# Four raw buffers for the routed weights, and accumulating transfers for the routed sums with a last stage that only copies

**Profile.** One profiled execution on the slowest core, in us unless ns is written; L12 is line 12 of the kernel. 1 busy time (PEld: TensorE's weight loads), 2 busy tenths in 40 slices (PEclk: granted clock), 3 DMA queues, 4 the chain that ended last, 5 costly groups with the idle time before them and its releaser, 6 DMA issues. The chain is left out here.

```text
span 1489.4 us, 28946 instructions
## 1 busy us (share of the span) xinstructions
PE 1214.1 (82%) x8222; PEld 913.3 (61%) x8223; DVE 863.7 (58%) x1869; ACT 553.5 (37%) x928; POOL 668.8 (45%) x679
## 2 busy tenths in 40 slices
PE   0363699999999999879877786999999999999300
PEld 0353689889988988646655554666666666666100
DVE  1374688888888888427655562444444444444355
ACT  2232355445445444113232221344444444444100
POOL 1355877777777777100466520222222222221475
PEclk9886899999999999999998898999999999999755
DMA  4242355455465453322544441222222222222599
GB/s 112 75 110 69 86 170 156 138 171 152 139 172 158 141 167 115 107 95 67 125 140 127 119 132 56 71 82 81 85 85 85 85 85 85 82 81 77 187 380 357
DMA packets 96843, 186.25 MB, mean 125 GB/s; under 512 B 13315, under 2 KB 21649, under 8 KB 96800
## 3 DMA queue, kind: packets, MB, share of 16 engines
q1 hardware_dynamic: 82640, 145.58, 32.1%
q0 software_dynamic: 14160, 40.13, 8.5%
HBM read 124.54 MB, written 61.12 MB: 125 GB/s over the span
## 5 line engine op out<-in xcount | busy, mean ns | idle before, releaser
L1357 PE MATMUL e_ps_gu<-gu_hi,e_xT 128*128 x1152 | 283.0, 315 | 0.0
L804 PE MATMUL a_ps_y<-a_kv_hi,a_toep_hi 128*128 128x288 f32 x640 | 205.4, 321 | 55.4 <-issue 48.5
L745 POOL TENSOR_TENSOR a_halves<-a_prods 128x512 f32<-128x512 f32 x128 | 163.2, 1287 | 71.3 <-DVE a_quarters L1007 47.0
L804 PE MATMUL a_ps_y<-a_kv_lo,a_toep_hi 128*128 128x288 f32 x640 | 194.1, 303 | 0.0
L804 PE MATMUL a_ps_y<-a_kv_hi,a_toep_lo 128*128 128x288 f32 x640 | 193.6, 302 | 0.0
L733 POOL TENSOR_TENSOR a_kv_lo<-a_kv,a_kv_hi 128x2304 fp32r<-128x2304 f32 x32 | 166.3, 5196 | 46.1 <-ACT a_kv_hi L886 36.7
L1357 PE MATMUL e_ps_gu<-gu_lo,e_xT 128*128 x576 | 181.1, 314 | 0.0
L1332 POOL COPY e_row_at<-slot_row 128x1 uint32 x72 | 26.8, 372 | 315.2 <-PE e_ps_x L1349 285.4
L804 PEld LDWEIGHTS a_ps_y<-a_kv_hi,a_toep_hi 128*128 128x128 f32 x640 | 125.9, 197 | 59.1 <-issue 57.7
L1357 PEld LDWEIGHTS e_ps_gu<-gu_hi,e_xT 128*128 128x128 f16 x1152 | 113.2, 98 | 53.3 <-issue 0.4
L1449 DVE SCALAR_TENSOR_TENSOR e_hid<-e_ps_gu,scales,e_gated 128x352 f32<-128x352 f32 x72 | 42.0, 583 | 173.6 <-PE e_ps_gu L1357 173.6
(11 more groups left out here) (200 smaller groups left out, 2906.6 us busy)
## 6 DMA issues: line engine op xcount, KB each, us to landing
y_sorted<-e_y SPq DMA_DIRECT2D x72, 256.0 KB, 2.0
a_c_in<-in_ctx SPq DMA_DIRECT2D x32, 256.0 KB, 4.0
a_x_in<-in_x SPq DMA_DIRECT2D x32, 256.0 KB, 4.1
a_toep_hi<-kpad SPq DMA_DIRECT2D x32, 256.0 KB, 3.6
a_toep_lo<-kpad SPq DMA_DIRECT2D x32, 256.0 KB, 4.3
a_x_again<-in_x SPq DMA_DIRECT2D x32, 256.0 KB, 3.5
x_rows<-a_x SPq DMA_DIRECT2D x32, 256.0 KB, 4.2
xn_rows<-a_xn SPq DMA_DIRECT2D x32, 256.0 KB, 4.2
```

Source lines behind the costliest of these rows:

```text
L745: pool.tensor_tensor(halves[:, lb, :, :].rearrange("p s (b j) -> p s b j", j=HD), pr[:, 0:FULL], pr[:, FULL:HD], ALU.add).then_inc(halves_ ...
L804: mm = pe.matmul(out, w[:, u, t], m[:, u, r, :].rearrange("p b n -> p (b n)"), start=(ib == 0 and k == 0), stop=(ib == lb and k == 2))
L1357: mm = pe.matmul(out, xT[:, u, a, kb, :], b[:, bass.ds(e, 1), kb, k * F:(k + 1) * F].rearrange("p a f -> p (a f)"), start=(kb == 0 and n = ...
```

**Timings so far.**

| what | before |
| --- | --- |
| time, median of 3 runs | 1488.57 us (1488.0 to 1491.4) |
| the profiled execution: its own time, its span | 1491.16 us, 1489.4 us |
| TensorE busy | 1214.1 us (82%) |
| VectorE, ScalarE, GpSimd busy | 863.7, 553.5, 668.8 us |
| 860 to 880 us (window): TensorE, VectorE busy of 20 us | 15.63, 13.08 us |
| 900 to 910 us (window, no weight pieces left): TensorE busy of 10 us | 10.00 us |
| 950 to 1000 us (routed tiles): TensorE, GpSimd busy of 50 us | 50.00, 10.86 us |
| 1420 to 1490 us (last stage): TensorE, GpSimd busy of 70 us | 0.00, 46.05 us |
| 1420 to 1490 us: share of the 16 DMA engines, GB/s | 0.98, 368 |

**Reference program.**

```python
h = layernorm(x)                        # 4096 tokens of 512
scores = softmax(h @ gate_w)            # 8 experts
topk_w, topk_idx = top_k(scores, 2)
comb = zeros((T, 8)).at[arange(T)[:, None], topk_idx].add(topk_w)
g = silu(einsum('td,edh->teh', h, w_gate)) * einsum('td,edh->teh', h, w_up)   # 352 wide
routed = einsum('teh,ehd,te->td', g, w_down, comb)
shared = silu(h @ sw_gate) * (h @ sw_up) @ sw_down
out = x + routed + shared               # all float32
```

**Patch.** In the window there are four raw buffers: two of their own and two that lie in the room of the last two experts' down parts (`down_hi`, `down_lo`), which the first 18 pieces use in turn of four; the last six use the first two, and they begin in two of every three steps. In `routed_tiles` the weight of a row is multiplied into its scale, and the result of a tile isn't stored in sorted order but added to its rows of `x2_dram` by an indirect transfer with an addition, one transfer after the other; empty rows go to 128 rows past the end, zeroed beforehand. The last stage copies `x2_dram` to the output, from DRAM to DRAM, by 16 transfers on two queues. The results of the routing that are needed only in the window share their room with the new tables of weights and rows.

```diff
-    def __init__(self, nc, ctx, s, sources, parts, scales, piece_at, tag, slots=1, plain_down=False):
+    def __init__(self, nc, ctx, s, sources, parts, scales, piece_at, tag, own, more=(), slot_of=None, plain_down=False):
...
-        self.piece_at, self.slots, self.plain_down = piece_at, slots, plain_down
+        self.piece_at, self.plain_down = piece_at, plain_down
+        slots = own + len(more)
+        self.slot_of = slot_of or (lambda n: n % slots)
...
     def loads_until(self, n):
-        return 16 * sum(2 if m % 3 == 2 else 1 for m in range(n + 1) if m % self.slots == n % self.slots)
+        return 16 * sum(2 if m % 3 == 2 else 1 for m in range(n + 1) if self.slot_of(m) == self.slot_of(n))
     def load(self, eng, step):
         for e, kind, n, m in self.pieces("load", step):
-            if n >= self.slots:
-                eng.wait_ge(self.lo_done, n - self.slots + 1)
-            for (raw, _, _), src in zip(self.views(kind, e, n % self.slots), self.sources(kind, e)):
+            i = self.slot_of(n)
+            before = [m for m in range(n) if self.slot_of(m) == i]
+            if before:
+                eng.wait_ge(self.lo_done, before[-1] + 1)
+            for (raw, _, _), src in zip(self.views(kind, e, i), self.sources(kind, e)):
...
-                eng.dma_start(raw, src).then_inc(self.loaded[n % self.slots], 16)
+                eng.dma_start(raw, src).then_inc(self.loaded[i], 16)
...
+            for k in range(LB):
+                sp.dma_start(x2_dram[s["TOKENS"]:s["TOKENS"] + P, k * P:(k + 1) * P], zero[:, 0:P]).then_inc(filled, 16)
...
-        begins = lambda n: 2 * n if n < 4 else n + 4
+        LATE = 3 * (E - 2)
+        begins = lambda n: 2 * n if n < 4 else n + 4 if n < LATE else n + 4 + (n - LATE) // 2
...
-        split = SplitPieces(nc, c, s, *routed_w, piece_at, "w_w_", slots=2)
+        raw_too = [a[:, E - 2:E, :, :].rearrange("p e c l -> p (e c l)").bitcast(F32) for a in routed_w[1][2:4]]
+        split = SplitPieces(nc, c, s, *routed_w, piece_at, "w_w_", 2, raw_too, lambda n: n % 4 if n < LATE else n % 2)
...
+            dve.tensor_scalar(empty, ps_r[0][:, P:P + NT], 0.0, None, ALU.is_equal).then_inc(emptied, 1)
+            dve.tensor_copy(slot_weight, ps_r[0][:, P:P + NT])
+            dve.wait_ge(emptied, 1)
+            dve.scalar_tensor_tensor(slot_sum, empty, past[:, :], ps_r[0][:, 0:NT], ALU.mult, ALU.max)
...
-        @block.sync
-        def _(sp):
-            def store(pair, u):
-                sp.wait_ge(y_done, no(pair, u) + 2)
-                pass_waits(sp, s)
-                sp.dma_start(y_dram[bass.ds((2 * pair + u) * P, P), :], y[:, u, :]).then_inc(stored[u], 16)
-            for u in range(2):
-                sp.sem_inc(stored[u], 16)
-            run_skewed(sp, tiles, [(4, store)])
-            for u in range(2):
-                sp.wait_ge(stored[u], 16 * pairs + 16)
         @block.gpsimd
...
-            run_skewed(pool, tiles, [(0, gather)])
+            def add(pair, u):
+                n = no(pair, u)
+                pool.wait_ge(y_done, n + 2)
+                pass_waits(pool, s)
+                pool.tensor_copy(sum_at[:, u, :], slot_sum[:, bass.ds(2 * pair + u, 1)]).then_inc(sum_row_done, 1)
+                pool.wait_ge(sum_row_done, n)
+                if not isinstance(pair, int) or n > 1:
+                    pool.wait_ge(added, 16 * n - 16)
+                pass_waits(pool, s)
+                pool.indirect_dma_start(out=x2_dram[:, :], out_offset=bass.IndirectOffsetOnAxis(ap=sum_at[:, u, :], axis=0),
+                                        in_=y[:, u, :], in_offset=None, compute_op=ALU.add).then_inc(added, 16)
+            run_skewed(pool, tiles, [(0, gather), (4, add)], peeled=3)
+            pool.wait_ge(added, 16 * tiles)
         @block.tensor
...
-                act.wait_ge(stored[u], 16 * pair + 16)
+                if not isinstance(pair, int) or pair > 0:
+                    act.wait_ge(added, 16 * no(pair, u) - 32)
...
-            run_skewed(act, tiles, [(0, high_x), (2, keep_hT), (1, swish), (1, high), (2, result)])
+            run_skewed(act, tiles, [(0, high_x), (2, keep_hT), (1, swish), (1, high), (2, result)], peeled=2)
         @block.vector
...
-                dve.tensor_tensor(yscale[:, u, :], hinv[:, u, :],
-                                  scales[:, bass.ds(e, 1), 2:3].rearrange("p a k -> p (a k)"), ALU.mult)\
-                   .then_inc(yscale_done, 1)
+                dve.scalar_tensor_tensor(yscale[:, u, :], hinv[:, u, :],
+                                         scales[:, bass.ds(e, 1), 2:3].rearrange("p a k -> p (a k)"),
+                                         slot_weight[:, bass.ds(2 * pair + u, 1)], ALU.mult, ALU.mult).then_inc(yscale_done, 1)
             def low(pair, u):
...
-def combine(nc, s, x2_dram, y_dram, slots, tops, out):
...
+def put_out(nc, s, x2_dram, out):
+    B, CH, HD = s["B"], s["CH"], s["HD"]
+    by_batch = x2_dram[0:s["TOKENS"], :].rearrange("(m b j) l -> b m (j l)", b=B, j=HD)
...
+        put = [c.enter_context(nc.semaphore(f"put{k}")) for k in range(2)]
...
-                    sp.dma_start(r[:, t % SL, :], x2_dram[t * P:(t + 1) * P, :]).then_inc(r_loaded[t % SL], 16)
...
-                    sp.dma_start(out[:, m * HD:(m + 1) * HD, :], o[:, m % SL, :]).then_inc(out_stored[m % SL], 16)
...
-                    pool.indirect_dma_start(out=g[:, t % SL, k, :], out_offset=None, in_=y_dram[:, :],
-                                            in_offset=bass.IndirectOffsetOnAxis(ap=slots[:, k, t:t + 1], axis=0))\
-                        .then_inc(g_loaded[t % SL], 16)
...
-                dve.scalar_tensor_tensor(acc[:, i, :], g[:, i, 0, :], tops[:, 0, t:t + 1], r[:, i, :], ALU.mult, ALU.add)\
-                   .then_inc(first_done, 1)
...
-                dve.scalar_tensor_tensor(o[:, i, :], g[:, i, 1, :], tops[:, 1, t:t + 1], acc[:, i, :],
-                                         ALU.mult, ALU.add).then_inc(out_done, 1)
+            for b in range(0, B, 2):
+                sp.dma_start(out[b, :, :].rearrange("(m j) l -> m (j l)", j=HD), by_batch[b]).then_inc(put[0], 16)
+            sp.wait_ge(put[0], 16 * (B // 2))
+        @block.scalar
+        def _(act):
+            for b in range(1, B, 2):
+                act.dma_start(out[b, :, :].rearrange("(m j) l -> m (j l)", j=HD), by_batch[b]).then_inc(put[1], 16)
+            act.wait_ge(put[1], 16 * (B // 2))
 def build(nc, x, ctx_in, ssm_kernel, dvec, gate_w, w_gate, w_up, w_down, sw_gate, sw_up, sw_down, out):
...
-    x2_dram = nc.dram_tensor("x2_rows", [s["TOKENS"], L], F32)
+    x2_dram = nc.dram_tensor("x2_rows", [s["TOKENS"] + P, L], F32)
...
-    y_dram = nc.dram_tensor("y_sorted", [s["SORTED_TILES"] * P, L], F32)
...
```

More of the change, by code:

```diff
@@ L103, in __init__ @@
         sem = lambda n: ctx.enter_context(nc.semaphore(tag + n))
-        self.raw = [sb(f"raw{i}", [P, max(self.LB * self.F, self.FB * self.L)]) for i in range(slots)]
+        self.raw = [sb(f"raw{i}", [P, max(self.LB * self.F, self.FB * self.L)]) for i in range(own)]
+        self.raw += more
         self.peaks, self.peak = sb("peaks", [P, slots, 2]), sb("peak", [P, slots, 2])
@@ L133, in loads_until, with clear @@
     def loads_until(self, n):
-        return 16 * sum(2 if m % 3 == 2 else 1 for m in range(n + 1) if m % self.slots == n % self.slots)
+        return 16 * sum(2 if m % 3 == 2 else 1 for m in range(n + 1) if self.slot_of(m) == self.slot_of(n))
     def load(self, eng, step):
         for e, kind, n, m in self.pieces("load", step):
-            if n >= self.slots:
-                eng.wait_ge(self.lo_done, n - self.slots + 1)
-            for (raw, _, _), src in zip(self.views(kind, e, n % self.slots), self.sources(kind, e)):
+            i = self.slot_of(n)
[3 more added lines that the diff above has]
+            for (raw, _, _), src in zip(self.views(kind, e, i), self.sources(kind, e)):
                 raw = raw if len(raw.shape) == 3 else raw.rearrange("p (c l) -> p c l", c=1)
-                eng.dma_start(raw, src).then_inc(self.loaded[n % self.slots], 16)
+                eng.dma_start(raw, src).then_inc(self.loaded[i], 16)
+    def clear(self, dve):
+        dve.memset(self.peaks[:, :, :], 0.0).then_inc(self.chain, 1)
+        dve.wait_ge(self.chain, 1)
     def peaks_of(self, dve, step):
@@ L148, in peaks_of @@
                 continue
-            i = n % self.slots
+            i = self.slot_of(n)
             dve.wait_ge(self.loaded[i], self.loads_until(n))
@@ L170, in scale_of @@
                 continue
-            i = n % self.slots
+            i = self.slot_of(n)
             dve.wait_ge(self.peak_done, m + 1)
             dve.tensor_tensor(self.peak[:, i, 0:1], self.peak[:, i, 0:1], self.peak[:, i, 1:2], ALU.max).then_inc(self.chain, 1)
-            dve.wait_ge(self.chain, 2 * m + 1)
+            dve.wait_ge(self.chain, 2 * m + 2)
```

(70 more changed lines are left out.)

**Outcome.**

| | before | after |
| --- | --- | --- |
| median | 1489.99 us | 1406.58 us |
| profiled execution: time, span | 1491.16, 1489.4 us | 1403.55, 1401.8 us |

What follows compares the result with a forecast made beforehand. It took transfers to bound the last stage, TensorE the routed loop, and raw loads, SyncE's order and GpSimd's work to limit the window: 1488.6 - 60 - 14 = 1415 us, with contention 1418, range 1394 to 1450.

Steps and rivals of the forecast that it cites:

- 60 us from the last stage: Last stage: about 100 us become about 40 when its transfers give way to a DRAM-to-DRAM copy of 8.4 MB.
- the 100 us behind TensorE's last work: Last stage: from TensorE's stop near 1389 us to 1489.4, bound by 33.84 MB of transfers at 338 GB/s.
- 11 us ahead of it: Ahead of the final copy: last accumulating transfer 8 us with index copy and issue, block's end about 3 us.
- The 29 us: Last stage: time taken for the 8.4 MB DRAM-to-DRAM copy, between 25 us at the old rate and 50 at half.
- kept its pace: Routed loop: a sum needs 4 to 6 us and fits, with its index copy, into a tile's 6.3 us.
- The forecast's feared case: Routed loop: 8 us from issue to landing paces the loop, 130 us more, about 1545 us; chance of slower 0.11.
- its 1.8 us for each tile: Routed loop, slower case: extra time per tile if sums pace the loop, 72 x 1.8 = 130 us.
- the failed step: Window: four raw buffers gain 14 us; the six late pieces have two buffers still.
- 0.7 us on 20 steps: Window: saving counted per step with four raw buffers, 14 us gained.
- near 8 us: Window: length of a step before the change, from 27 steps in about 215 us.
- all 69.5 us of VectorE's wait: Window: VectorE's wait before the change, taken as wholly for raw weights; four buffers remove the wait for the buffer.
- a bound of 6.6 us a step: Window: GpSimd's need per step for four scatters and one reduction, (63.9 + 18.7) / 16 + 1.4.

**Why the forecast held, and the step of it that failed.**

The kernel went from 1489.99 to 1406.58 us; forecast were 1418 us, as 60 us from the last stage and 14 from the window.

**The main cause is the last stage's bytes.** The forecast said that the 100 us behind TensorE's last work are bound by 33.8 MB of transfers, and that a copy of 8.4 MB from DRAM to DRAM takes 29 us, with 11 us ahead of it for the last sum (the accumulating transfer of one tile) and the block's end. From ScalarE's last result to the end the trace shows 97.25 us before and 41.55 after: 30.10 us of copy and 11.45 us ahead of it. That is 55.7 us, a little under the forecast's 60. TensorE's last matmul before ends at 1391.4 us and not near 1389, so 98 us lay behind it and not 100. The 29 us were a choice between 25 and 50 us without a working, and that they came so near is in part luck.

With only the window's loads put back as they were, the kernel takes 1429.64 us, 4.1% under the kernel before, near 61 us, and behind the last result its trace has 41.5 us. That transfers are the limit and not the 64 gathers that GpSimd issues, 65.15 us of its time in that stage, was tried on the kernel before: with plain loads of as many bytes, issued by ScalarE, it takes 1484.18 us, ratio 0.9953, and its last stage still 91.43 us, with the DMA engines busy for 0.98 of it (0.95 before) and VectorE, which adds the results, for 47.84 us. The Trainium skill says in "DMA: Bandwidth & Descriptors", section "Issuing engines are not separate DMA queues", that transfers run on the same 16 DMA engines whichever engine starts them, and that starting them from several engines saves only the time of starting them. The run agrees: without the gathers 5.8 of 97.25 us went; what of that the gathers' form cost and what GpSimd's issue was not separated.

**The routed loop kept its pace, as forecast.** The forecast gave a sum 4 to 6 us from issue to landing, inside the 6.3 us of a tile; it lands in 4.9, and the 72 tiles take 466.29 us after 467.89. GpSimd waited for an earlier sum for 6.1 us in 72 tiles:

```profile
L1361 POOL DMA_INDIRECT x_rows<-e_y,e_sum_at x72 | 114.8, 1595 | 71.5 <-POOL e_sum_at L1355 61.3 <-DMA x_rows<-e_y,e_sum_at 6.1 <-issue 4.2
```

In this line of the trace after, 72 sums cost GpSimd 114.8 us, 1.6 us each, in a stage where it had room. The margin is smaller than the landing time says. The last but one sum landed 4.81 us after its issue; the last sum, which waited for that, was issued 5.59 us after the last but one. First the landing, from the chain that ended last, then both issues in GpSimd's timeline:

```profile
1356.93 4.81 DMA x_rows<-e_y,e_sum_at
```

```profile
1356.93 1.56 POOL L1361 DMA_INDIRECT x_rows<-e_y,e_sum_at  x1 [0.82 <-POOL e_sum_at L1355]
1362.52 1.56 POOL L1361 DMA_INDIRECT x_rows<-e_y,e_sum_at  x1 [1.92 <-DMA x_rows<-e_y,e_sum_at]
```

So by an estimate from these rows the chain of sums could go round in about 5.6 us, against the 6.3 of a tile. The forecast's feared case, a landing of 8 us that paces the loop, left out these 0.8 us between a landing and the next issue, and its 1.8 us for each tile should have been 1.7 by its own numbers (8 less 6.3).

**The window gave 23 to 28 us instead of 14: the failed step.** In the window the routed weights come in 24 pieces, one to a step at most; VectorE takes each piece's peak as soon as it is loaded, and beside most of them GpSimd sends the scatters, the transfers that write the pairs of row number and weight. The traces give 28.4 us, the timed ratios 23: 0.9438 of the kernel before with the whole change, 0.9593 with the window's loads put back. The forecast counted four buffers as 0.7 us on 20 steps and gave the new spacing of the last six pieces nothing, since they have two buffers still. Each undone by itself shows both terms. Buffers: with two buffers the window's part up to the end of the scatters takes 198.45 us (before), 194.73 and 198.79 us, with four 184.34 and 178.17. Spacing: with one late piece in each step the part behind it takes 64.41, 64.80 and 66.54 us, with two pieces in three steps 56.26 and 55.07. The timed ratios were 0.951 with four buffers and the old spacing and 0.9534 with two buffers and the new one. By these the buffers are worth 12 to 14 us, the forecast's size, and the spacing 9 to 11 us, which the sum lacked; each of these differences is uncertain by 4 to 7 us.

The waits of VectorE ahead of the peaks show where the spacing's gain came from. In the part behind the scatters, before (859 to 925 us) and after (837 to 894 us), with the wait in total, the number of times and the longest:

```profile
DVE w_w_peaks L154 <- issue: 10.2, 3, 4.0
DVE w_w_peaks L154 <- DMA w_w_raw<-in_L_ffn_w_down: 6.1, 2, 3.4
```

```profile
DVE w_w_peaks L164 <- issue: 5.2, 3, 3.2
```

A free step between pieces lets a load start further ahead of its use: the load of the third late piece was issued 4.9 us ahead of its reduction before and 8.2 us after, and 16.3 us of waiting ahead of the peaks became 5.2. Before, the late pieces were packed into steps that waited, while the last steps of the window had none.

The size of a step was misread as well. The forecast divided 215 us by 27 steps, near 8 us; that mean holds the shorter steps ahead of the second group of scatters (6.6 us) and the free ones at the window's end (6.0 us). Between these two reductions of the kernel before lie 14 steps:

```profile
734.82 0.32 POOL L164 PARTITION_ALL_REDUCE w_w_peak<-w_w_peaks  x1
...
859.85 1.71 POOL L164 PARTITION_ALL_REDUCE w_w_peak<-w_w_peaks  x1 [3.13 <-DVE w_w_peaks L154]
```

A step took 8.93 us there (125.03 us in 14 steps) and takes 7.47 after. With two buffers it took 8.67 to 8.93 us, with four 7.47 to 7.72, so the buffers saved about 1.2 us on 14 steps and not 0.7 on 20. That the forecast's 14 us for them came out is luck: two wrong factors, whose product lies near what the timed runs gave. The forecast also put all 69.5 us of VectorE's wait ahead of the peaks down to raw weights, where the row names a load for 20.1 of them; with the change the wait fell to 30.3 us.

GpSimd's scatters, named as a bound of 6.6 us a step, do hold it back: with a quarter of them a step takes 6.88 us and the kernel 1391.20 us, in a single execution, while GpSimd's wait for peaks beside the scatters grows from 14.8 of 104.6 us to 60.8 of 96.3. What else bounds a step at 6.88 us stays open. TensorE's granted clock moved too. It was 0.91 in the window's first part before and 0.96 after, each a mean between its levels of 1.2 and 2.4 GHz, and TensorE was busy there for 163.32 us with 872 matmuls before and for 154.85 us with 883 after. Whether the higher clock shortened the steps or the shorter waits raised the clock is not shown.

That the total came within 12 us is helped by two errors that go against each other: the last stage gave 4 us less than forecast, the window at least 9 more.

**What to carry to other kernels.**

Where a stage is bound by transfers, count its bytes: here sums made in DRAM while TensorE was busy replaced 33.8 MB at the end by 8.9. Here a chain of accumulating transfers cost the loop nothing, because its own period, landing and next issue together, was shorter than the loop's (about 5.6 of 6.3 us); that margin is the first thing to read from the trace. When loads ahead of use are short of buffers, look at where the pieces lie as well: free steps between the last six pieces were worth 9 to 11 us here, two more buffers 12 to 14.

**What the runs showed of the hardware.**

- The same 80 GB/s, as the profile counts them, in the routed tiles took a DMA share of 0.25 with a plain store for each tile and 0.46 with an accumulating scatter.
- A sum of 256 KB that is added to its target landed in 4.9 us, a plain store of as much in 2.0 us and a gather in 3.3 to 3.6 us; the sum's issue took GpSimd 1.6 us, that of a gather 1.0 us. From a landing to the issue of the sum that waited for it passed 0.8 us.
- The copy from DRAM to DRAM ran at 279 GB/s over its 30.10 us, counted once for each byte; the loads, gathers and stores of the last stage before ran at 348 GB/s, plain loads in the gathers' place at 370 GB/s.
